# Last layer's tail as one stage by chunks, its weights loaded during the attention; second graph layer prepared inside the first

## The edit

The seven stages of the tail become one, `stage_tail`, unrolled over the chunks. Its weights are held by a new class, `TailWeights`, and SP issues their 31 loads in the attention, behind the eighth load of counts. In the tail, PE's order for a chunk c is: the 16 halves of the MLP's first layer, among them the turns of the next chunk's first norm (behind halves 3, 6 and 9) and of the last chunk's second norm (12, 14 and 15); the projection of chunk c + 2; the logits of c - 1; the MLP's second layer of c; the nets of c - 1. DVE's order is: second norm of c - 1, residual of c + 2, route of c - 1, first norm of c + 2, two sums on X, the MLP's results, the experts' biases of c - 1 (20 operations in place of the matmuls, and a sum), the nets' results of c - 1. PSUM has three banks for first layers, three for results, two for turns and logits. SP loads the parked arrays by chunks and stores each chunk when it is done.

The diff also changes the graph layers. The one-head layer's weights are loaded and folded in the eight-head layer's weight stage. Its projection follows the eight-head aggregation on PE in the same stage: 18 tiles (`EARLY`) at once, the others after the last round's ELU, which DVE and ACT now make in place of ACT and POOL. The greatest logit, the factors and the messages move into `stage_gat_one_head`, the messages in five groups of five tiles, and the first tile's counts are a load of their own. The weights of the eight-head layer, the edge stages' scratch and the messages share one buffer (`place`). The diff, cut:

```diff
 def stage_gat_weights(core, g, W, a_src, a_dst, H, then):
+                sp.dma_start(g2.wx[:, :, 0:F], W2.rearrange("(k p) n -> p k n", p=P)).then_inc(s_w2, 16)
+                for k, row in enumerate((a_src2, a_dst2)):
+                    sp.dma_start(ab[:, 2 + k, :], row...partition_broadcast(P)).then_inc(s_w2, 16)
+                dve.wait_ge(s_w2, 48)
+                for k, out in ((2, g2.wx[:, :, F]), (3, wd2[:, :, 0])):
...
 def stage_gat_aggregate(core, g, b, H, g2):
+    EARLY, ELU_AFTER, SLOTS = (NP - CW) // P, 12, 4
+        def project(pe, t):
+            if t == EARLY:
+                pe.wait_ge(s_y, ROUNDS - 1)
+                pe.wait_ge(s_last, 2)
+            if t >= SLOTS:
+                pe.wait_ge(s_h, t - SLOTS + 1)
...
+                for t in range(NT):
+                    project(pe, t)
-                for m in range(3):
-                    elu_part(act, m, ROUNDS - 1)
+                for t in range(NT):
+                    read_h(act, t)
+                    if t == ELU_AFTER:
+                        last_exp(act)
+                    if r == ROUNDS - 1:
+                        break
+                last_elu(dve)
...
 def stage_gat_one_head(core, g, b, a, route):
+                sp.dma_start(cbuf[:, 0, 0, :], rows[0][:, 0, 0:TN]).then_inc(s_first, 16)
+                find_greatest(dve)
+                make_messages(dve, 0)
                 bound_rho(dve, 0)
                 for i in range(NTC):
                     for t in range(NT):
                         make_weights(dve, i, t)
+                        if i == 0 and t % ST == MESSAGES_AT and t // ST + 1 < NL:
+                            make_messages(dve, t // ST + 1)
...
 def stage_attention(core, a, kT, msg, tw):
                     sp.dma_start(cbuf[:, U % CR, :], rows[t][:, columns(r)]).then_inc(s_c[U % CR], 16)
+                    if U == CR - 1:
+                        tw.load(nc, sp, a)
...
-def stage_out_proj(core, a, T, parked):
-def stage_route(core, Wr, br, b2, wf, E_, softmax_first):
-def stage_nets(core, nets, wf=None, out_bias=None):
-def stage_store(core, out):
+def stage_tail(core, tw, parked, out):
+    NE, EL, RING, SLOTS = tw.experts, 8, 3, 3
+    FLIPS_1, FLIPS_2, ROOT_AT = (3, 6, 9), (12, 14, 15), 5
+        def wait_up(pe, n):
+            if n >= RING:
+                pe.wait_ge(s_act, n - RING + 1)
+        def wait_down(pe, n):
+            if n >= RING:
+                pe.wait_ge(s_read, n - RING + 1)
...
+            def _(sp):
+                for c in range(NTC):
+                    if c >= SLOTS:
+                        sp.wait_ge(s_feat, c - SLOTS + 1)
+                    sp.dma_start(feat[:, c % SLOTS, :, :], parked[0][:, chunk(c), :]).then_inc(s_t[c % SLOTS], 16)
+                    sp.dma_start(X[:, chunk(c), :], parked[1][:, chunk(c), :]).then_inc(s_x[c], 16)
...
+            def _(pe):
+                for c in range(NTC):
+                    for n, (m, h) in enumerate(ALL_HALVES):
+                        mlp_up(pe, c, m, h)
+                        if n in FLIPS_1 and c + 1 < NTC:
+                            flip(pe, 1, c + 1, FLIPS_1.index(n))
+                        if n in FLIPS_2 and c:
+                            flip(pe, 2, c - 1, FLIPS_2.index(n))
+                    if c + 2 < NTC:
+                        project(pe, c + 2)
+                    if c:
+                        logits(pe, c - 1)
+                    mlp_down(pe, c)
...
+            def _(act):
+                    if c + 2 < NTC:
+                        root(act, 1, c + 2)
+                    if c == LAST_C:
+                        root(act, 2, LAST_C)
+                    if c:
+                        for n, (net, l) in enumerate(MOE_UPS):
+                            read_moe(act, c - 1, net, l)
...
+            def _(dve):
+                for c in range(NTC):
+                    if c:
+                        norm(dve, 2, c - 1)
+                    if c + 2 < NTC:
+                        finish_projection(dve, c + 2)
+                    if c:
+                        route(dve, link, c - 1)
+                    if c + 2 < NTC:
+                        norm(dve, 1, c + 2)
+                    add_features(dve, c)
+                    finish_mlp(dve, c)
+                    if c:
+                        add_expert_biases(dve, c - 1)
+                    if c == LAST_C:
+                        norm(dve, 2, LAST_C)
+                    if c:
+                        finish_moe(dve, c - 1)
+                route(dve, link, LAST_C)
+                add_expert_biases(dve, LAST_C)
+                finish_moe(dve, LAST_C)
```

More of the change, by code:

```diff
@@ L39 @@
 NTC = NT // TC
-AHEAD = max(CH, TN)
 EPS = 1e-5
@@ L1114, in make_rho @@
                 act.wait_ge(s_w, (i - 1) * NT)
[L1115 removed]
+            nc.scalar.activation(rho[:, i % 2, :, :], row[:, :, 0:TH], ACT.Exp, bias=bias[:, 1:2], scale=-0.8).then_inc(s_exp, 1)
         def bound_rho(dve, i):
@@ L1248, in _ @@
             def _(act):
+                act.wait_ge(s_bias, 3)
+                nc.scalar.activation(av[:, :], es[:, :], ACT.Exp, bias=bias[:, 0:1], scale=0.2).then_inc(s_av, 1)
+                nc.scalar.activation(kap[:, :], es[:, :], ACT.Exp, bias=bias[:, 1:2], scale=0.8).then_inc(s_av, 1)
                 make_rho(act, 0)
@@ new lines, in _ @@
+                stored = 0
+                for c in range(NTC):
+                    sp.wait_ge(s_read, down_no[(NE - 1, c, TC - 1)] + 1)
+                    whole = TC if c < LAST_C else TC - 1
+                    first = c * TC
+                    sp.dma_start(out[first * P:(first + whole) * P, :].rearrange("(t p) f -> p t f", p=P),
+                                 X[:, first:first + whole, :]).then_inc(s_out, 16)
+                    stored += 16
+                sp.dma_start(out[(NT - 1) * P:N, :], X[0:LAST, NT - 1, :]).then_inc(s_out, 16)
@@ new lines, in _ @@
+                project(pe, 0)
+                project(pe, 1)
+                for g in range(3):
+                    flip(pe, 1, 0, g)
+                for c in range(NTC):
[11 more added lines that the diff above has]
+                    if c:
+                        last = c == LAST_C
+                        for net, l in MOE_UPS[:5]:
+                            moe_up(pe, c - 1, net, l)
+                        moe_down(pe, c - 1, "s")
+                        if last:
+                            for g in range(3):
+                                flip(pe, 2, LAST_C, g)
+                        for e in range(2, NE):
+                            moe_up(pe, c - 1, e, 1)
+                            moe_up(pe, c - 1, e - 1, 2)
+                            moe_down(pe, c - 1, e - 2)
+                            if last and e == 2:
+                                logits(pe, LAST_C)
+                        moe_up(pe, c - 1, NE - 1, 2)
+                        moe_down(pe, c - 1, NE - 2)
+                        moe_down(pe, c - 1, NE - 1)
```

874 lines of the change are left out of this document (517 added, 357 removed).

## The program it belongs to

```python
# layer 0: two graph attention layers (8 heads, then 1), then routed experts
h = (x @ W).reshape(N, heads, D)
e = leaky_relu(sum(h * a_src)[src] + sum(h * a_dst)[dst], 0.2)
alpha = segment_softmax(e, dst)
out = segment_sum(h[src] * alpha, dst) + b          # elu after it
# layer 1: masked attention over the edges, then, for each node:
feat = feat + att @ Wp + bp
h = layernorm(feat, ln_g, ln_b)
x = x + feat + gelu(h @ W1 + b1) @ W2 + b2          # 256 -> 1024 -> 256
t = layernorm(x)
g = softmax(t @ gW + gb)                            # 4 experts, the best 2, again softmax
x = x + shared(t) + sum_e w[e] * expert_e(t)        # 256-256-128-256 and 256-128-64-256, relu
```

## The kernel as it stood

| what | us |
|---|---|
| runs, median (lowest to highest of 3) | 3943.07 (3938.35 to 3947.17) |
| the profiled execution, own time | 3937.97 |
| its span | 3936.2 |
| mean granted clock of TensorE | 0.905 of full speed |
| last eight-head aggregation to the first one-head one | 1519.0 to 1600.4 |
| tail: first instruction of the out-projection to the span's end | 3367.0 to 3936.2 |
| of it: out-projection, norm, MLP weights | 3367.0 to 3448.0 |
| MLP | 3448.0 to 3629.3 |
| norm | 3629.3 to 3652.5 |
| router | 3652.5 to 3719.9 |
| expert weights | 3719.9 to 3737.2 |
| shared and expert nets | 3737.2 to 3921.9 |
| store | 3921.9 to 3936.2 |

### Profiler output for the unedited kernel

How to read it: one execution, slowest core, us unless ns; L and a number is a source line. 1 busy time by engine, 2 the same in 40 slices (tenths; PEclk the granted TensorE clock), 3 DMA queues, 4 the chain that set the end, 5 groups by cost and what they waited for, 6 DMA issues and landing times. The chain is left out here.

```text
span 3936.2 us, 45956 instructions
## 1 busy us (share of the span) xinstructions
PE 3080.1 (78%) x15883; PEld 1596.0 (41%) x15885; DVE 2844.2 (72%) x3328; ACT 2147.6 (55%) x3036; POOL 352.4 (9%) x492
## 2 busy tenths in 40 slices
PE   3023776788888885899499589999999999398597
PEld 2022333333333322788467343333333333276554
DVE  4977987699999994455444649999999999402333
ACT  2000367799999994111133149888988988022032
POOL 0000000001111111000044100111111110000000
PEclk8556998999999997999699789999999999799599
DMA  1000134344444441443422323333333332200000
GB/s 46 0 0 0 55 137 156 131 117 114 113 114 116 114 114 47 169 148 130 127 61 65 134 73 86 91 87 88 89 89 89 89 90 73 93 6 0 17 0 33
DMA packets 189330, 324.97 MB, mean 83 GB/s; under 512 B 33072, under 2 KB 136734, under 8 KB 188632
## 3 DMA queue, kind: packets, MB, share of 16 engines
q1 hardware_dynamic: 172920, 293.84, 24.8%
q0 software_dynamic: 16224, 28.69, 2.6%
HBM read 254.01 MB, written 61.88 MB: 80 GB/s over the span
## 5 line engine op out<-in xcount | busy, mean ns | idle before, releaser
L902 PE MATMUL acc<-weights,messages 128*64 128x400 f32 x3200 | 606.2, 511 | 95.3 <-DVE weights L970 67.8
L2088 PE MATMUL acc<-weights,values 128*64 128x400 f32 x3200 | 630.3, 515 | 2.9 <-DVE weights L2215 1.5
L2215 DVE SCALAR_TENSOR_TENSOR weights<-x,counts 128x1600 f32<-128x1600 f32 x304 | 554.9, 1825 | 17.2 <-ACT x L2182 6.9
L970 DVE SCALAR_TENSOR_TENSOR weights<-rho,kappa,counts 128x800 f32<-128x800 f32 x400 | 412.7, 1070 | 4.8 <-PE acc L902 4.4
L2179 ACT ACTIVATE x<-scores 128x800 f32<-128x800 f32 x496 | 408.2, 850 | 14.5 <-PE scores L2075 14.0
L2075 PE MATMUL scores<-q,k 32*128 32x400 f32 x3200 | 387.1, 553 | 32.1 <-ACT x L2177 31.3
L902 PEld LDWEIGHTS acc<-weights,messages 128*64 128x64 f32 x3200 | 205.2, 137 | 492.9 <-issue 207.7
L922 ACT ACTIVATE maxima<-rho,wx 128x800 f32<-128x800 f32 x400 | 362.0, 954 | 26.0 <-DVE weights L975 16.9
L975 DVE TENSOR_TENSOR weights<-maxima,counts 128x1600 f32<-128x1600 f32 x200 | 362.5, 1813 | 4.8 <-ACT maxima L927 4.8
L927 ACT ACTIVATE maxima<-maxima,kappa 128x800 f32<-128x800 f32 x400 | 360.7, 951 | 0.0
L2088 PEld LDWEIGHTS acc<-weights,values 128*64 128x64 f32 x3200 | 194.9, 136 | 389.4 <-issue 347.8
(11 more groups left out here) (316 smaller groups left out, 3625.3 us busy)
## 6 DMA issues: line engine op xcount, KB each, us to landing
counts<-edge_counts SPq DMA_DIRECT2D x200, 400.0 KB, 3.2
counts<-edge_counts SPq DMA_DIRECT2D x400, 200.0 KB, 2.4
edge_counts<-counts_out SPq DMA_DIRECT2D x40, 1000.0 KB, 4.2
counts<-edge_counts SPq DMA_DIRECT2D x25, 1600.0 KB, 7.7
w_first<-in_L_ffn_W_dram SPq DMA_DIRECT2D x8, 512.0 KB, 9.8
w_second<-in_L_ffn_W_dram SPq DMA_DIRECT2D x8, 512.0 KB, 9.7
y<-sums POOLq DMA_DIRECT2D x32, 100.0 KB, 2.6
denominators<-sums_of_weights POOLq DMA_DIRECT2D x32, 100.0 KB, 3.8
```

Of the source, the lines that this page charges most:

```text
L902: ins = nc.tensor.matmul(acc[64 * o:64 * o + 64, p, h, 0:CH], msg[:, t, r % 2 * Q + q, :], w[:, T % WR, q, half(h)], start=(t == 0), stop= ...
L970: nc.vector.scalar_tensor_tensor(out=w[:, T % WR, q, :], in0=rho[:, r % 2, q, :], scalar=kap[:, t, j:j + 1], in1=cbuf[:, T % CR, :], op0=A ...
L2088: ins = nc.tensor.matmul(acc[64 * e:64 * e + 64, p, 0:CH], msg[:, t, r % KF * 2 + p, D * e:D * e + 2 * D], w[:, U % WR, 2 * p + e, :], sta ...
L2215: ins = nc.vector.scalar_tensor_tensor(out=w[:, U % WR, :, :], in0=out, scalar=EXP_HI, in1=counts, op0=ALU.min, op1=ALU.mult)
```

## On the chip

Change in run time: -4.1%.

The changed kernel takes 3780.36 us (median of 4 runs, 3777.26 to 3783.81) against 3945.03 for the kernel before (4 runs): 0.9586 of it, interval 0.9569 to 0.9602, faster by 165 us where 186 were forecast. The profiled execution takes 3778.65 (span 3776.9), 159.3 less than that of before.

| stretch | before | after | change | forecast |
|---|---|---|---|---|
| start to the end of the last eight-head aggregation | 1519.0 | 1520.7 | +1.7 | 0 |
| from there to the first one-head aggregation | 81.3 | 42.1 | -39.2 | -50.8 |
| to the start of the experts' stage | 321.9 | 323.0 | +1.1 | 0 |
| experts, norm, keys and values | 396.9 | 400.1 | +3.2 | 0 |
| attention | 1047.8 | 1052.5 | +4.7 | 0 |

What follows compares the result with a forecast made beforehand. In the tail PE waits for DVE, ACT or loads, and stages do not overlap. Gains of 50.8 (A), 135 (B) and 0 (C) sum to 186; 3937.97 less that is 3752, with the median's 5.1, 3757 us; range 3730 to 3810.

Steps and rivals of the forecast that it cites:

- A: Graph layers: preparing the one-head layer inside the eight-head stages gains 50.8 us, down to 40 at the other end.
- The rival that the stage's end stays: End of the eight-head stage: the slow end is not hidden, A loses 9.3 us, time 3766; chance 0.20.
- the greatest logit (1583.05 to 1585.18, 2.1): Head of the one-head stage: the greatest logit was costed at 2.1 us ahead of the first aggregation.
- B: Tail: merging it into one stage takes 434 us against 569.2, gain 135; bounds 104 to 173.
- 0.7, 2.3, 8.9 and 11.6: Tail, PE's waits in us: ACT's tables 0.7, fourth down tile 2.3, last root 8.9, last chunk's route and biases 11.6.
- Chunk 3's 73.0: Tail: chunk 3, without projection and first norm, takes 73.0 us.
- the 6 forecast for them: Tail: handovers, a dozen of 0.5 us, cost 6 us.
- C: Attention: loading the tail's weights there costs 0; 31 issues take 18 us within 30 us of slack, worst stall 55.
- An attention that has grown: Attention: a longer one in the changed kernel's trace was named as a sign that the prediction is wrong.
- Table changes: Tail, rival: five ACT table loads of 1.28 us in each of four chunks, all exposed, time 3780; chance 0.05.
- The queues in order: Tail, rival: DVE's 21 us of small operations stand exposed in each of four chunks, time 3836; chance 0.11.
- The clock: Tail, slower case: TensorE is granted the lower clock, PE's 376 us of work nearly doubles, time 4114; chance 0.04.

Runs made afterwards that it cites:

- the early code: The changed kernel plus an extra max over partitions (of zeros, read by nobody) on POOL in the eight-head stage's last round; 3763.46 us, 0.9554 of before.

## Looking back

### Why the prediction was right, and where it was not

*A, what holds.* 17 of PE's 18 early tiles, the ELU on DVE and ACT (DVE's last operation ends 3.6 us after its division; 3.8 forecast), the tiles behind it, and the end of the stage in 0.3 us. The rival that the stage's end stays falls: 15 us after POOL's last issue it is not seen.

*A, what failed:* "the greatest logit (1583.05 to 1585.18, 2.1)". The row was read where its cost was covered. POOL had had the projection's 25 us to get ready for the max, and the change took just that cover away while it moved the step. It measured 11.7 in place of 2.1 (1548.26 to 1559.93); the early code brings the gap back to 32.7, near the 30.6 of the forecast. This is 9.6 of the 11.5 us that the gap missed. Of the rest, the projection's end has 1.4, since the eighteenth tile comes behind ACT's ELU, which the term left out. The first row of the greatest logit has 0.9: it comes 1.4 us after the projection in place of 0.5.

*B, right in its chunks, with one wait right by luck.* Every chunk is within 1.5 us. The waits were named with their place: 0.7, 2.3, 8.9 and 11.6 are 0.31, 2.04, 9.57 and 10.96, and moving calls took the last three away. For 2.3 and 8.9 the mechanism is the one forecast. The 11.6 was put down to DVE's route and biases, 5.4 + 10.2 = 15.6, less what PE has ahead. The trace has 13.7 us of PE work ahead (3724.64 to 3738.39), so these terms leave 1.9. The wait came out at 10.96 because DVE waits 9.91 in the route for ACT, which the prediction did not name. Chunk 3's 73.0 is 1.5 more than the terms given for it (70.8 and 0.7); it measured 72.5, with 1.1 of waits for ACT. The end was under-sized by 6.9, the head by 2.6 (PE waits 2.03 and 4.61 us for DVE's residuals), the store by 1.9. The chunk times had no handovers to add, so the 6 forecast for them cover more than half of this, and 4.5 us are left: that the tail's sum came so near is in part luck.

*C, right in sum, too easy in its terms:* 31 issues took 23.8 us, not 18, and DVE waited once, for 0.5 us. An attention that has grown was a sign of being wrong; it did grow, but by its rounds at 0.97 and not by the loads.

*What the sum left out* are the stages that the change does not touch: 10.7 us against it in this pair of profiles. Attention's 4.7 are rounds at 0.97, whose number differs from profile to profile; some 2 us in keys and values come with the graph part in every run. The forecast took the profiled execution, which had only three such rounds, and added an offset to the median, which cannot hold this.

*The other rivals.* Table changes: two loads in a row cost PE 0.3 us and three 1.8, not five loads their full 6.4. The queues in order: DVE is busy 41 us of a chunk's 78 and PE waits under 3. The clock: granted 0.98 or more in the chunks.

### What to carry to other kernels

Merging stages into one by chunks pays what the sum of PE's terms says, if each wait is placed by the order of the queues; and the waits that are left can be taken away by moving single calls, if the trace names them. Follow a wait past its first engine: here PE waited for DVE, and DVE for ACT. A duration read under a cover is no price: ask of each step that a change moves what its engine did in the time before it, and what it will have time for after. Where the first use of an instruction behind another kind costs its engine ten microseconds, use it once before, while the engine is idle, and behind the last use of the other kind.

### What was not expected of the hardware

POOL took 9.6 to 11.0 us before the max over partitions behind other work, with the DMA engines busy 0.97 to 0.99 of the time, and 5.8 to 5.9 us before the extra max, with them busy about 0.3. It took 11 to 12 us before the first row of numbers behind the max. With the instruction already used, the max followed its data by 0.55 us. TensorE's granted clock also falls for short stretches within dense work. A round of the attention at 0.97 was 1.63 us longer than one at 1.00. The last 32 rows of the MLP's down layer took 8.86 us in chunk 1 and 7.17 in chunk 2, behind the same wait (2.04 and 2.05); the windows of the changed kernel over the two (columns as in the earlier trace rows):

```profile
3442.00:3450.90 8.90, 8.82 (x33) 7.49 (x34) 1.11 (x4) 0.00 (x0) 0.00 (x0) 0.81 0.32 132
3521.90:3528.90 7.00, 7.00 (x33) 6.17 (x34) 0.99 (x3) 0.00 (x0) 0.00 (x0) 1.00 0.01 2
```

The granted shares are 0.81 and 1.00, for 33 instructions of PE each. The loss is of like size in the three places: 1.63 us in a round, 1.69 here, 1.68 in chunk 1 of the run with one more table change.
